# Moving fp8 quarter sums and two kinds of loads to GpSimd, spreading w2's pieces, and lagging the out-projection by one more unit

## The edit

Four things. The 44 pieces of w2 are spread anew: blocks 8 and 9 of the 11 take 18 each instead of 14 and 15, the last block 8 instead of 15. Of the 44 sums in the last block, GpSimd takes T1 and T3 (22), VectorE keeps T2 and T4, from tile 3 on, two a tile. The loads of x and of the first pass's results go from SyncE's queue to GpSimd's, behind the output stores, both for tile t+2 once tile t has been stored. Out-projection and `finish` follow the matmuls by two units instead of one.

```diff
         elif _hb < NHB - 1:
-            _n = 1 if _t >= 1 and len(_q2) > (30 if _hb == NHB - 3 else 15) else 0
+            _n = 2 if _t in (5, 11) else 1
...
-        elif _t <= 7:
-            for _ in range(2):
+        elif _t <= 6:
+            for _ in range(2 if _t < 2 else 1):
...
-        def load_x(t):                      # on SyncE, called between turn_h and load_h
-            if t >= 2:
-                sy.wait_ge(s_o[t % 2], 64 * (t // 2))
-            sy.dma_start(out=xo(t), in_=dr["x"][t * 128:(t + 1) * 128, :]
-                         ).then_inc(s_xo[t % 2], 16)
-            for i in range(2):
-                sy.wait_ge(s_pa[i], 64 * (t // 2 + 1))
-            if t >= 2:
-                sy.wait_ge(s_ev, 4 * (t - 2) + 4)
-            sy.dma_start(out=pt(t), in_=dr["part_scr"][t * 128:(t + 1) * 128, :]
-                         ).then_inc(s_pl[t % 2], 16)
...
-                load_x(0)
-            P = n // 4 - NP2 - 1
-            if n % 4 == 0 and P >= 0:
-                load_x(2 * P + 1)
             turn_h(n)
             if n + 2 < NHP:
                 load_h(n + 2)
-            if n % 4 == 3 and P >= 0:
-                load_x(2 * P + 2)
-        load_x(NT - 1)
...
+            if kind == "b" and hb == NHB - 1 and t <= 10:     # GpSimd
+                if t == 0:
+                    g.wait_ge(s_mm, END_U[("1", NHB - 2)] + 1)
+                    g.wait_ge(s_mm, END_U[("3", NHB - 2)] + 1)
+                    g.wait_ge(s_q2, QORD[QPIECE[("2", KH - 1, 0)]] + 1)
+                for n in (2 * t, 2 * t + 1):
+                    if n < QH:
+                        g.tensor_tensor(T1(n), B12(n), B11(n), ALU.subtract, saturate=False
+                                        ).then_inc(s_t1, 1)
+                    else:
+                        g.drain()
+                        i = n - QH
+                        g.tensor_tensor(T3(i), B22(i), B12(i), ALU.subtract, saturate=False
+                                        ).then_inc(s_t3, 1)
...
+        def load_x(t):                                        # GpSimd
+            if t >= 2:
+                g.wait_ge(s_o[t % 2], 64 * (t // 2))
+            g.dma_start(out=pt(t), in_=dr["part_scr"][t * 128:(t + 1) * 128, :]
+                        ).then_inc(s_pl[t % 2], 16)
+            g.dma_start(out=xo(t), in_=dr["x"][t * 128:(t + 1) * 128, :]
+                        ).then_inc(s_xo[t % 2], 16)
+        g.wait_ge(s_mf, NM1)
+        for i in range(2):
+            g.wait_ge(s_pa[i], 64 * NP2)
+        load_x(0)
+        load_x(1)
         for v in range(4 * NT):
             t, cb = v // 4, v % 4
             g.wait_ge(s_ev, v + 1)
             g.dma_start(out=dr["out"][t * 128:(t + 1) * 128, cb * 512:(cb + 1) * 512],
                         in_=xo(t)[:, cb * 512:(cb + 1) * 512]).then_inc(s_o[t % 2], 16)
+            if cb == 3 and t + 2 < NT:
+                load_x(t + 2)
...
-        pe.wait_ge(s_tf, 4 * QH)
+        pe.wait_ge(s_tf, 2 * QH)
+        pe.wait_ge(s_t3, QH)
...
-            if v == 0:
+            if v == 1:
                 pe.wait_ge(s_op, 16)
-            else:
-                out_proj(v - 1)
+            if v >= 2:
+                out_proj(v - 2)
+        out_proj(4 * NT - 2)
...
-                    for n in range(3 * t, min(3 * t + 3, 4 * QH)):
-                        w2_sum(n)
+                    for n in range(2 * t - 6, min(2 * t - 4, 2 * QH)):
+                        if n >= 0:
+                            w2_sum(n)                         # T2 and T4 alone; T2 waits for T1
...
-            if w >= 1:
-                finish(w - 1)
+            if w >= 2:
+                finish(w - 2)
```

More of the change, by code:

```diff
@@ L475, in build_core_program @@
     s_ht = [SEM(f"s_ht{i}") for i in range(2)]
+    s_t1 = SEM("s_t1")
     s_tf = SEM("s_tf")
+    s_t3 = SEM("s_t3")
     s_sf = SEM("s_sf")
@@ L1026, in w2_sum @@
             f, i = n // QH, n % QH
-            if i == 0:
-                v.drain()
             if f == 0:
[L1030 to L1034, removed]
-            else:
-                v.tensor_tensor(T3(i), B22(i), B12(i), ALU.subtract, saturate=False).then_inc(s_tf, 1)
+                v.wait_ge(s_t1, i + 1)
+                v.tensor_tensor(T2(i), B22(i), T1(i), ALU.subtract, saturate=False
+                                ).then_inc(s_tf, 1)
+            else:
+                if i == 0:
+                    v.drain()
+                v.tensor_tensor(T4(i), B21(i), T2(i), ALU.subtract, saturate=False
+                                ).then_inc(s_tf, 1)
         def h_sum(P, j):
@@ L1227, in _ @@
                 h_cast(n)
+        finish(4 * NT - 2)
         finish(4 * NT - 1)
```

## The program it belongs to

```python
xn = layernorm(x)                        # x: (8, 2048, 2048), one (2048, 2048) per core
s  = recurrent_branch(xn)                # D=96 channels, 16 states, ends in y @ out_proj_W.T + layernorm(xn)
def bitlinear(x, w):                     # int8-valued activations, weights in {-1, 0, 1}
    return einsum('bsd,hd->bsh', act_quant(x), weight_quant(w))
h  = silu(bitlinear(xn, w1)) * bitlinear(xn, w3)      # (2048, 5632)
g  = silu(bitlinear(h, w2))                           # (2048, 2048)
x  = x + s * g
```

## Where the time went without the edit

| what | before |
|---|---|
| median of 3 runs | 2184.03 us |
| profiled execution: its time, span of its slowest core | 2166.33 us, 2164.8 us |
| granted TensorE clock of that core | 0.966 |
| busy: PE, DVE, ACT, POOL | 2003.9, 1143.4, 891.4, 307.3 us |
| GpSimd tensor_tensor, 96x1024 f32 | 2670 ns each |
| matmuls of L816 from 1300 us on (first and last start 1299.7 and 1461.1) | 639, spaced 0.217 us at clock 1.00 |
| granted clock in 1300 to 1400, 1400 to 1450, 1450 to 1500 us | 0.95, 0.97, 0.86 |
| second pass: spacing of its undisturbed units | 5.61 us |
| second pass: out-projections that end a wait, on the chain that ended last | start at 1826.09, 1878.38, 1931.03, 1981.67, 2033.06, 2084.16 us |

### One profiled run, no edit

How to read it: one execution, slowest core, us unless ns; L and a number is a source line. 1 busy time by engine, 2 the same in 40 slices (tenths; PEclk the granted TensorE clock), 3 DMA queues, 4 the chain that set the end, 5 groups by cost and what they waited for, 6 DMA issues and landing times.

```text
span 2164.8 us, 27740 instructions; the slowest of 8 cores (2152.2 to 2164.8 us)
## 1 busy us (share of the span) xinstructions
PE 2003.9 (93%) x9478; PEld 960.5 (44%) x9478; DVE 1143.4 (53%) x1488; ACT 891.4 (41%) x885; POOL 307.3 (14%) x329
## 2 busy tenths in 40 slices
PE   3776999999999999999999999887999989899997
PEld 2775444444444444444444444333444434344443
DVE  5997120015787765556524345685344445555554
ACT  3896776544222256666635453331221212222210
POOL 0000001001443332333200000102111100000000
PEclk8888999999999999999999999998999999999998
DMA  9998999987899979998958576667977877777762
GB/s 296 302 340 278 311 317 323 328 271 236 286 303 303 291 235 318 292 324 277 312 189 284 208 271 218 243 198 215 246 189 183 216 228 201 204 208 213 208 175 83
DMA packets 220182, 547.68 MB, mean 253 GB/s; under 512 B 114220, under 2 KB 114220, under 8 KB 180780
## 3 DMA queue, kind: packets, MB, share of 16 engines
q1 hardware_dynamic: 145084, 378.61, 57.0%
q0 software_dynamic: 28880, 83.40, 12.8%
q10 hardware_dynamic: 46080, 83.91, 11.0%
HBM read 416.33 MB, written 106.43 MB: 241 GB/s over the span
## 4 chain that ended last, share of the span: by engine, by line
PE 77%; DMA 7%; DVE 6%; SPq 3%; ACT 3%; issue 2%; DVEq 1%; ACTq 0%; POOLq 0%; POOL 0%
PE ps L816 52%; PE ps L841 11%; PE ps L891 9%; DMA stg<-h_scr 3%; DMA stg<-w1B 3%; SPq L557 2%; PE ps L871 2%; PE ps L730 1%; PE ps L755 1%; DMA out<-at 1%; SPq L584 1%; ACT i L1267 1%; ACT i L1279 0%; DVE sh L1209 0%; DVE sh L1206 0%
## 5 line engine op out<-in xcount | busy, mean ns | idle before, releaser
L816 PE MATMUL ps<-wq,qx 128*128 128x512 fp8e4 x5536 | 1201.9, 380 | 19.1 <-ACT sh L1356 15.1
L816 PEld LDWEIGHTS ps<-wq,qx 128*128 128x128 bf16 x5536 | 542.4, 98 | 677.9 <-issue 30.5
L1267 ACT ACTIVATE i<-stg,th 128x2048 int16<-128x2048 f32 x132 | 262.0, 1997 | 235.0 <-DVE wq L1000 75.0
L1111 DVE TENSOR_TENSOR sh<-ps,sh 128x512 f32<-128x512 f32 x154 | 105.9, 688 | 294.5 <-PE ps L816 244.4
L1260 ACT ACTIVATE stg<-stg 128x2048 f32<-128x2048 f32 x120 | 228.9, 1912 | 52.4 <-DMA stg<-w1B 21.0
L1000 DVE TENSOR_SCALAR wq<-i 128x2048 fp8e4<-128x2048 int16 x88 | 121.2, 1379 | 194.5 <-ACT i L1267 193.8
L1279 ACT ACTIVATE i<-stg,hsq 128x1408 int16<-128x1408 f32 x64 | 93.5, 1462 | 244.3 <-DMA stg<-h_scr 238.9
L1356 ACT ACTIVATE sh<-ps,sx 128x512 f32<-128x512 f32 x154 | 104.6, 679 | 187.8 <-PE ps L816 158.9
L841 PE MATMUL ps<-at,qx 128*128 128x512 fp8e4 x704 | 162.1, 383 | 10.9 <-DVE at L1036 10.9
L891 PE MATMUL ps<-wq,qx 128*128 128x512 fp8e4 x640 | 159.0, 398 | 3.4 <-DMA at<-outprojT 3.4
L1175 DVE TENSOR_TENSOR sh<-ps,sh 128x512 f32<-128x512 f32 x96 | 66.4, 691 | 124.0 <-PE ps L841 118.6
(11 more groups left out here) (135 smaller groups left out, 1648.7 us busy)
## 6 DMA issues: line engine op xcount, KB each, us to landing
stg<-w2T SPq DMA_DIRECT2D x88, 1024.0 KB, 7.7
stg<-w1B SPq DMA_DIRECT2D x84, 1024.0 KB, 11.4
stg<-w3B SPq DMA_DIRECT2D x84, 1024.0 KB, 10.8
stg<-h_scr SPq DMA_DIRECT2D x64, 704.0 KB, 6.1
h_scr<-sh ACTq DMA_DIRECT2D x154, 256.0 KB, 6.7
at<-bc_scr POOLq DMA_DIRECT2D x64, 384.0 KB, 10.8
at<-x SPq DMA_DIRECT2D x21, 1024.0 KB, 6.1
at<-part_scr SPq DMA_DIRECT2D x16, 1024.0 KB, 8.7
```

The source lines that it names most:

```text
L816: ins = pe.matmul(bank(u)[:], qx[:, t * C + c * 128:t * C + (c + 1) * 128], wq_s((m, hb))[:, c * HB:(c + 1) * HB], start=(c == 0), stop=(c ...
L1111: v.tensor_tensor(gs(g), bank(u)[:], gs(g), ALU.mult).then_inc(s_eb, 1)
L1267: sc.activation(i16_s(n), stg_s(p), AF.Copy, scale=wscale(PIECES[p][1])).then_inc(s_pc, 1)
```

## Forecast, written ahead of the run

TensorE was taken to bound the kernel nearly everywhere, with its late waits to be won: 27 + 33 + 3 = 63 us, from 2184 to 2121 or from the profiled 2166 to 2103; forecast 2116 us, range 2092 to 2152.

## Measured

The kernel now needs 2.9% less time.

The changed kernel takes 2124.03 us against 2187.13 us in the same comparison (medians), a ratio of 0.9714 with a 95% interval of 0.9651 to 0.9777: faster by 49 to 76 us. Each median is over four executions, one of which ran slower throughout (2486.43 and 2468.01 us); the ratio and its interval leave that one out. The profiled execution took 2123.57 us with a span of 2121.8 us on its slowest core, core 6; the median over the cores' spans fell from 2158.0 to 2106.7 us. L828, L853, L904 and L884 are the lines that were L816, L841, L891 and L871.

The account below looks back on a forecast made before the run.

Parts of the forecast that it names:

- a term of 3 us of its own: Second pass: the out-projection's wait for outprojT, 3.4 us, goes too; counted as 3 us.
- The mis-sized term: Second pass: x's loads in GpSimd's queue start the transpose some 7 us earlier; 33 of about 38 us lost counted.
- counted 27 of it as won: Last block: 22 sums and seven clips off VectorE leave about 6.8 us a tile; 27 of 34 us won.
- The step that failed: Last block: 22 sums (27 us) leave VectorE; GpSimd's 22 at 2.67 us are 59 us of 111, in time.
- the range allowed for: 2092 to 2152 us, since GpSimd's loads may come late and seven pieces more in blocks 8 and 9 may cost a little.
- The way to slower: Last block: GpSimd's 22 sums take 220 us, first pass over 100 us late, kernel about 2250 us; chance of slower 0.05.

Follow-up runs that it names:

- the second-pass half alone: Against the kernel before: loads of x and partial results in GpSimd's queue, out-projection and epilogue two units behind, last block as before; 2149.98 us, ratio 0.9825.

## Review

### Why the prediction came out right in sum, and where it was wrong

The forecast was 2116 us with a range of 2092 to 2152, from terms that add up to 63 us; the kernel took 2124.03 us, and the comparison says 63 us (49 to 76). That the two figures of 63 agree so closely is partly luck. The stages, read on all cores, add up to 41 + 24 + 3 - 11 = 57 us: one term was 5 us too small, and a cost of 11 us was missing.

**The main cause: the place of x's loads in SyncE's queue.** The prediction said that the loads of x and of the first pass's results, which wait for an output store, hold up the transpose and the load of h behind them in SyncE's in-order queue, and with them the out-projection; for taking them out it counted 33 us. Right in kind, too small in size. The second pass fell from 405.1 to 364.0 us. Two kernels that both have the changed last block and a lag of one unit, and differ only in the queue of these loads, took 2165.39 and 2127.38 us and 404.2 and 366.1 us for the second pass: the queue is worth 38 us. The extra lag is worth 2 us of second pass on the new queue (366.1 to 364.0, the one wait for outprojT, which had a term of 3 us of its own; 2127.38 and 2124.03 us are not told apart), and on the old queue it costs 28 (404.2 to 432.3 us; the kernel then took 2188.1 us, with 48 us of out-projection waits on its slowest core). The mis-sized term is my cut from 38 us to 33, made for no reason that a row gave. The 38 itself was read off spacings of 51.6 us where 44.9 were needed, 6.7 us at each of six waits, which is 40. All of it came back, the slower matmuls after each wait too: after such a wait 22 matmuls took 5.84 us instead of 4.75, and from 1850 to 1900 us the granted clock is now 1.00 where it was 0.93.

**The last block.** In the last of the first layer's 11 blocks VectorE clips pieces of w2 and forms T1 to T4, the sums of w2's quarters; the first product of the second layer waits for the last of them, T3. The prediction read its loss as 34 us, 23 in the units and 11 before the first product, and counted 27 of it as won. Measured: 24 in the units and 3 before the first product. The size is right; the reason was only half right. That VectorE's 44 sums were what had to move was wrong: with all 44 sums back on VectorE and only the pieces of w2 spread anew, the block lost 4.2 us instead of 23.1, and the kernel took 2116.15 us. So 19 of the 24 us are the spread's. The sum that should have told: where no clip falls in a tile, VectorE takes 6.4 us for it with three sums (in the kernel before the transposes of h already stood 6.4 us apart), under the 6.9 us of matmuls. The two clips a tile of the first eight tiles (2.4 us) lift that to about the 9 us that I had worked out. Which part of a piece's work cost the time, its clip or the loads and scalings that come with it, no run took apart. In the kernel before, from 1340 to 1420 us, ScalarE stood 53.6 us waiting for VectorE's clips before it could scale the next piece, which speaks for the clips; but the chain that ended last also runs there over a piece's store (3.98 us) and the next one's load (7.76 us).

The 8 us that are left before the first product wait for ScalarE, which empties the last bank behind a scaling that waits for a load of h. The prediction took that gap as T3's alone; what would remove the rest was not tried.

**What was not in the sum: 11 us given back in the first pass** (268.1 to 279.1 us). The first pass was to stay as it was. The step that failed is the one that said GpSimd's 22 sums at 2.67 us are 59 us of a block of 111, in time, and that the 22 taken off VectorE are 27 us. They were in time, 48 to 49 us in all. But the step asked only what they cost GpSimd and left VectorE's own sums at 1.22 us. While GpSimd summed, a VectorE sum took 2.98 us and its cast 1.93 instead of 0.52; its 22 sums took 39 to 42 us, where all 44 had taken 54. So 12 to 14 us were taken off VectorE, not 27, and the tiles in which h is requantized took it 10.3 us each. The sixth transpose of h slid from 2.6 us before the first product to as much as 3.2 us after it, met there GpSimd's reads of w2's stored pieces, and took 13.57 us on one core.

That the shared sums cause the loss is shown: the kernels in which GpSimd takes half of the sums have a median first pass of 273.6 to 279.1 us, those in which VectorE takes all 268.1 to 268.6. The collision with the reads as the link between is shown for single cores (with the reads put late, 268.9 instead of 285.9 us on one) and not for the whole, since there other cores waited where the reads then stood. Moving the sums thus won 5 us in the block and 2 before the first product and lost 11: by the stages it cost 4 us, and the ratios to the kernel before (0.9663 to 0.9723 without it, 0.9651 to 0.9777 with it) don't say which is better.

The Trainium skill, SBUF — State Buffer, section Who interferes with whom, says that a VectorE instruction with two SBUF inputs contends with a GpSimd instruction that reads SBUF, and that a cast in a two-port mode does too, the later one waiting for the whole of the other. The trace agrees: while VectorE forms two T4 sums and GpSimd its own, they go one for one, VectorE at 2.98 us each and GpSimd's starts 2.94 us apart; a cast that began within a GpSimd sum ended 0.4 us after it; and the product from PSUM (0.68 us) kept its time.

**The way to slower** (GpSimd at 10 us a sum) did not come: T1 took 2.0 us a piece. In the second pass the loads of x by GpSimd landed later than SyncE's (9.6 us instead of 5.7 in the median), as the range allowed for, those of the first pass's results did not (7.5 instead of 8.7), and it cost nothing: the second pass ran at its 5.61 us a unit.

### What to carry to other kernels

Look in an in-order queue for the entry that waits for the end of the work ahead (here an output store): everything behind it waits too, and here another queue was worth 38 us with no instruction made faster. When work is moved to GpSimd, price what it does to VectorE's instructions that run at the same time, not only its own duration; where a block is over its limit in some of its tiles only, spreading work into blocks with room may do most of it (19 of 24 us here). An added lag and a moved queue that arrive together are to be tested apart, and each on the other's old and new state: the lag was worth 2 us on the new queue and cost 28 on the old.

### What the runs showed of the hardware

**The sums on two engines took turns.** fp8 128x1024 with both inputs in SBUF: VectorE 1.22 us and GpSimd 2.01 us alone, 2.98 and 2.78 us together. VectorE's in the changed kernel, core 0, 1320 to 1480 us (busy us, mean ns, idle before), eleven of T4 and eleven of T2:

```profile
L1048 DVE TENSOR_TENSOR qx<-at,qx 128x1024 fp8e4<-128x1024 fp8e4 x11 | 20.2, 1873 | 0.1
L1043 DVE TENSOR_TENSOR qx<-at,wq 128x1024 fp8e4<-128x1024 fp8e4 x11 | 18.4, 1712 | 0.0
```

**A low clock at the start.** The first layer's code from 240 to 360 us is the same in the kernel before and with the second-pass half alone, yet in the latter's profile core 4 ran it at a granted clock of 0.81 with TensorE never idle:

```profile
300.00:320.00 20.00, 20.00 (x78) 8.31 (x77) 2.46 (x2) 16.21 (x18) 0.00 (x0) 0.81 0.62 199
320.00:340.00 20.00, 20.00 (x78) 8.31 (x77) 8.29 (x6) 10.23 (x11) 1.19 (x2) 0.81 1.00 326
340.00:360.00 20.00, 20.00 (x91) 8.90 (x90) 0.00 (x0) 12.84 (x16) 3.49 (x3) 0.96 1.01 321
```

78 matmuls in 20 us, where the same core of the kernel before had 95 at clock 1.00; from 240 us on it stood for some 110 us and cost 18. In the kernel before's profile no core had it; in the others some cores lost 4 to 18 us to it. It stood on some cores and not on others with the same code, and so a difference of 10 us between two spans says little; the losses after 1300 us and the passes, read by stage, are free of it. What sets it stays open.
